# Another order of the last 64 tiles of each pass, closer attention steps, and both ends of the program

### What does this kernel compute?

```python
xn = layernorm(x)                            # x: 8 x 4096 x 2048
q, k, v = xn @ Wq, xn @ Wk, xn @ Wv          # 16 heads of 128, plus biases
qf, kf = elu(q) + 1, elu(k) + 1
# causal linear attention in chunks of 128 tokens, state carried from chunk to chunk
s = attention(qf, kf, v) @ Wo + bo           # "o"
f = (xn * ln_w + ln_b) @ ternary(W)          # "f": W rounded to -1, 0, 1 by its mean size
y = x + s * silu(f)
```

### What was edited?

After the 8 tiles of f's first block, the order of the 64 groups was 4 tiles of o, then f and o by turns (24 pairs), then 4 of o. It becomes o with an f behind four of every five o's; the first o tile stays group 8, and the fifth moves from group 13 to 15. The attention steps left over stand 3 instead of 4 half groups apart (the last output after half group 13 instead of 17). At the start the third block of x is requested once the first quarter of v's weights has landed, not the second, and the fourth block once the second has, not the third. At the end the last tile has bias times silu plus x made ahead of its matmuls, so two VectorE steps stand behind them; and SyncE issues its store.

```diff
 def fo_order():
-    turn = [(0, m, False) for m in range(8)] + [(0, m, True) for m in range(4)]
-    for j in range(24):
-        turn += [(1 + j // 8, j % 8, False), ((4 + j) // 8, (4 + j) % 8, True)]
-    return turn + [(3, m, True) for m in range(4, 8)]
+    turn = [(0, m, False) for m in range(8)]
+    nf = 8
+    for no in range(32):
+        turn.append((no // 8, no % 8, True))
+        while nf < 32 and nf - 8 < 4 * (no + 1) // 5:
+            turn.append((nf // 8, nf % 8, False))
+            nf += 1
+    return turn
...
-TAIL = {1: (27, 28, None), 3: (None, None, 28),
-        5: (28, 29, None), 7: (None, None, 29),
-        9: (29, 30, None), 11: (None, None, 30),
-        13: (30, 31, None), 15: (None, None, 31),
-        17: (31, None, None)}
+TAIL = {1: (27, 28, None), 2: (None, None, 28),
+        4: (28, 29, None), 5: (None, None, 29),
+        7: (29, 30, None), 8: (None, None, 30),
+        10: (30, 31, None), 11: (None, None, 31),
+        13: (31, None, None)}
...
+            sync.wait_ge(s_w[0][0], 16)
+            load_first(2)
             sync.wait_ge(s_w[0][1], 16)
-            load_first(2)
-            sync.wait_ge(s_w[0][2], 16)
             load_first(3)
...
+            last = NP * 32 - 1
+            sync.wait_ge(s_yd, last + 1)
+            sync.dma_start(out=y_out[S - 128:S, D - 512:D], in_=xy[last % 4]
+                           ).then_inc(s_yl, 16)
+            sync.wait_ge(s_yl, 16)
...
-            store_y(NP * 32 - 1)
             for i in range(4):
-                gpsimd.wait_ge(s_ys[i], 16 * (NP * 32 // 4))
+                gpsimd.wait_ge(s_ys[i], 16 * (NP * 32 // 4 - i // 3))
...
+            def evict_last_o(p, n, m):
+                j = (p * 4 + n) * 8 + m
+                k = p * 8 + 4 + n
+                vector.wait_ge(s_yd, j)
+                vector.wait_ge(s_silu, j + 1)
+                chained(vector.tensor_tensor(to[j % 2][:, :], brow[k % 2][:, :],
+                                             sg[m], ALU.mult))
+                vector.wait_ge(s_xr[j % 4], 16 * (j // 4 + 1))
+                chained(vector.tensor_tensor(xy[j % 4], to[j % 2][:, :], xy[j % 4],
+                                             ALU.add))
+                i = FO_STEP[n, m, True]
+                vector.wait_ge(s_mm, mm_group(p, i))
+                vector.tensor_tensor(to[j % 2][:, :], bank_of("g", p, i)[:, :],
+                                     sg[m], ALU.mult).then_inc(s_oev, 1)
+                vector.wait_ge(s_oev, j + 1)
+                vector.tensor_tensor(xy[j % 4], to[j % 2][:, :], xy[j % 4],
+                                     ALU.add).then_inc(s_yd, 1)
```

More of the change, by code:

```diff
@@ L445, in build_nc @@
         s_yd = sem("yd")
+        s_yl = sem("yl")
         s_kft = sem("kft")
@@ L1430, in _ @@
                         n, m, o = of_fo(i)
-                        if o:
+                        if o and (p, n, m) == (NP - 1, 3, 7):
+                            evict_last_o(p, n, m)
+                        elif o:
                             evict_o(p, n, m)
```

### What did one profiled run look like?

One profiled execution on the slowest core, in us unless ns is written; L12 is line 12 of the kernel. 1 busy time (PEld: TensorE's weight loads), 2 busy tenths in 40 slices (PEclk: granted clock), 3 DMA queues, 4 the chain that ended last, 5 costly groups with the idle time before them and its releaser, 6 DMA issues.

```text
span 2329.2 us, 45922 instructions; the slowest of 8 cores (2315.1 to 2329.2 us)
## 1 busy us (share of the span) xinstructions
PE 2276.5 (98%) x15242; PEld 1218.0 (52%) x15242; DVE 1363.0 (59%) x2734; ACT 710.2 (30%) x1252; POOL 848.8 (36%) x792
## 2 busy tenths in 40 slices
PE   5999999999999999999999999999999999999998
PEld 2445555444469455544448745554445955554443
DVE  5225777756663577655565367765556357775444
ACT  3135555324400444412220144432220034441000
POOL 0100000111148877400036877800014887740000
PEclk9999999999999999999999999999999999999999
DMA  8999677788855888979994798978996578775552
GB/s 205 190 228 207 137 179 186 174 233 221 184 102 99 122 129 127 161 169 242 227 186 65 107 126 128 131 170 222 231 212 121 87 111 110 110 147 140 157 155 81
DMA packets 270869, 368.06 MB, mean 158 GB/s; under 512 B 169776, under 2 KB 169776, under 8 KB 262448
## 3 DMA queue, kind: packets, MB, share of 16 engines
q0 software_dynamic: 67264, 163.61, 39.7%
q1 hardware_dynamic: 183936, 167.82, 31.1%
q10 hardware_dynamic: 19440, 33.69, 6.4%
HBM read 406.98 MB, written 50.33 MB: 196 GB/s over the span
## 4 chain that ended last, share of the span: by engine, by line
PE 92%; DMA 4%; DVE 1%; ACT 1%; issue 1%; POOL 0%; DVEq 0%; SPq 0%; ACTq 0%; POOLq 0%
PE pj L1501 43%; PE pj L1575 25%; PE pj L1568 10%; PE pj L1518 9%; DMA y<-xys 1%; PE px L1665 1%; ACT xys L841 1%; DMA ring<-w_v 1%; PE pa L1647 1%; DMA xln<-x 1%; PE po L1681 1%; PE po L1684 1%; DMA xys<-x 1%; DMA big<-otok 0%; PE px L1640 0%
## 5 line engine op out<-in xcount | busy, mean ns | idle before, releaser
L1501 PE MATMUL pj<-ring,big 128*128 128x512 bf16 x4992 | 1095.3, 381 | 14.1 <-DMA ring<-w_v 4.2
L1501 PEld LDWEIGHTS pj<-ring,big 128*128 128x128 f16 (+1 forms) x4992 | 487.4, 98 | 599.1 <-issue 27.9
L1575 PE MATMUL pj<-big,ring 128*128 128x512 f16 x2688 | 608.2, 379 | 6.0
L1575 PEld LDWEIGHTS pj<-big,ring 128*128 128x128 bf16 x2688 | 253.2, 98 | 290.4 <-issue 14.6
L755 POOL DMA_DIRECT2D y<-xys x128 | 69.7, 545 | 753.6 <-DVE xys L1375 725.5
L920 ACT ACTIVATE sgs<-tf 128x512 bf16<-128x512 f32 x128 | 80.6, 629 | 515.8 <-DVE tf L1353 477.8
L1518 PE MATMUL pj<-big,ring 128*128 128x512 f16 x1024 | 230.8, 379 | 0.0
L1568 PEld LDWEIGHTS pj<-ring,big 128*128 128x128 f16 x4032 | 225.6, 98 | 1.4
L1568 PE MATMUL pj<-ring,big 128*128 128x128 bf16 x4032 | 226.1, 219 | 0.0
L841 ACT COPY xys<-pj 128x512 f32<-128x512 f32 x144 | 84.2, 584 | 408.2 <-PE pj L1575 408.2
L1367 DVE TENSOR_TENSOR to<-pj,brow 128x512 f32<-128x512 f32 x128 | 88.3, 690 | 183.5 <-PE pj L1501 183.3
(11 more groups left out here) (124 smaller groups left out, 2110.8 us busy)
## 6 DMA issues: line engine op xcount, KB each, us to landing
ring<-w_qk POOLq DMA_DIRECT2D x192, 256.0 KB, 7.1
stg<-w_f SPq DMA_DIRECT2D x32, 1024.0 KB, 7.6
xys<-x ACTq DMA_DIRECT2D x128, 256.0 KB, 6.0
y<-xys POOLq DMA_DIRECT2D x128, 256.0 KB, 6.1
xln<-x SPq DMA_DIRECT2D x28, 1024.0 KB, 8.6
ring<-wscf SPq DMA_DIRECT2D x48, 512.0 KB, 7.7
ring<-wsco SPq DMA_DIRECT2D x40, 512.0 KB, 7.7
ring<-w_vq POOLq DMA_DIRECT2D x72, 256.0 KB, 7.4
```

The source lines that it names most:

```text
L1501: last = tensor.matmul(bank[:, :], src(k, m), ring[c % 3][:, k * 512:(k + 1) * 512], start=(k == 0), stop=(k == NT - 1))
L1575: last = tensor.matmul(bank[:, :], weights(k), tokens(k, 0, 512), start=(k == 0 and fresh), stop=(k == 7), skip_group_check=add_on or k0 > ...
```

### What were the times without the change?

| | |
|---|---|
| time, median of 3 runs | 2330.57 us (2329.24 to 2579.12) |
| the profiled execution's own time | 2330.7 us |
| span, slowest core (core 1) | 2329.2 us |
| spans of the 8 cores | 2316.1, 2329.2, 2325.1, 2315.9, 2315.1, 2321.6, 2327.3, 2316.7 us |
| busy, core 1: TensorE, VectorE, GpSimd, ScalarE | 2276.5, 1363.0, 848.8, 710.2 us |
| chain that ended last | PE 92%, DMA 4%, the rest 4% |

### Faster or slower?

Run time went up by 1.3%.

The changed kernel is slower: 1.0132 times the time before, interval 1.0085 to 1.0179.

A forecast was written before the change was run, and what follows sets the result against it. TensorE was taken to bound the kernel, busy 2276.5 of 2329.2 us, so only its gaps could be won. Terms of -4, -4, -1.5 and -2 us made -12 us on core 1: 2318 us, 8 times in 10 within 2309 to 2329.

The forecast's parts named there:

- a sum of gaps that close: Whole kernel, core 1: TensorE's gaps in passes, start and end shrink by 12 us together, to about 2318 us.
- the waits for the attention outputs go: Passes 2 to 4: first o tiles' 4.1 us wait for transposes of the last attention outputs should go, -4 us, core 1.
- the 4 us wait of the first pass goes: First pass: TensorE's 4.0 us wait for VectorE's f tile, behind a y store and x load, should go, -4 us.
- the start gains 1.5 us: Start: x's third block loads some 3 us sooner against a 4.2 us wait, the weights' last quarters later: -1.5 us.
- the end gains 2 us: End: one 0.70 us VectorE step with its gap and GpSimd's 1 us of issuing drop out: -2 us.
- The strongest way to be slower: Each pass: buffers return after 7 or 8 groups, slow stores stall TensorE some 4 us: 2340 us; no separate chance given.

The follow-up runs named there:

- the run with the layer-norm steps moved: Changed kernel, new order and early weights kept, next pass's layer-norm steps moved 0 to 2 groups to follow f tiles: 2346.4, 2350.6 and 2355.6 us, ratio 1.0096.

### Why was the prediction wrong?

The main cause: in the second and third pass of the new order the next pass's first weights are requested some 7 us sooner, while the DMA transpose of a block of the next x is still under way, and on some cores the transfers then slow down, until a load of x takes 26.7 us and stores of y 25 to 35 us (the trace of the slowest core), x comes late, and VectorE and then TensorE stand, for 14.55 us at the longest. Three comparisons show it. With the old order put back alone the kernel took 2325 and 2326 us instead of 2350 to 2373. With the new order kept, a fifth buffer for x and y and the weights requested behind group 51 as before, it took 2317 to 2325 us; the same with the early request took 2351 to 2369. And in the old order, with the layer-norm steps, loads and DMA transposes of the next x moved two groups towards the weights, it took 2337 to 2358 us. A smaller part is the shorter round of the four buffers for x and y, by itself in the first pass, which has no DMA transposes of x: all eight cores wait 2.4 to 6.2 us there where none did, none does with the old order, and with a fifth buffer it is at most 2.3 us.

- *Predicted: 2318 us, 2309 to 2329, by a sum of gaps that close.* Measured: 2350 to 2373 us, 1.0132 times the time before. The step that failed is the sum itself: it held only waits that the trace before showed, and took every transfer that showed no wait as unmoved. The order of the tiles also sets when a block of weights is done with, and so when the next is requested: o's third block ended with group 49 instead of 51. In the trace 15.1 us between transpose and request became 7.7 (11.6 at the longest wait, where the transpose itself took 37.6 us), and on the four cores that lost most, the weights took 30 to 32 us to land instead of 11 to 13.
- *Predicted: the waits for the attention outputs go, -4 us on the slowest core.* They went on all cores (1.6 to 4.1 us). Right.
- *Predicted: the 4 us wait of the first pass goes, as the fifth o tile now stands 7 groups behind the first instead of 5.* It went on the four cores that had it. But the first pass gained nothing: some 50 us later every core now waits 2.4 to 6.2 us for the next pass's normed x, behind an o tile whose x came late; on core 2 the store before that x took 28.4 us. The step took a store's 18.28 us as the longest, and in the third pass one took 35.1.
- *Predicted: the start gains 1.5 us.* TensorE's waits in the first 70 us were 27.0 us before and 27.7 after, mean of the cores, and undoing the start left 2355 to 2371 us: no gain. The wait for the third block of x (2.5 to 5.3 us on each core) did go, but the wait for the first weights rose, on core 2 from 5.2 to 8.8 us: with the DMA engines busy 0.87 to 0.89 of the first 70 us there, the earlier x was paid for by the weights.
- *Predicted: the end gains 2 us.* From the next-to-last o tile's first VectorE step to the end of the span it was 12.9 us before and 9.5 after, so 3.4 us: right, undersized.
- *The strongest way to be slower, as predicted: denser o tiles bring a buffer round after 7 or 8 groups instead of 8, slow stores stall TensorE by 4 us a pass, 2340 us.* In the first pass it came as priced (2.4 to 6.2 us on each core). In the second and third the place was right, buffers that wait for stores and loads; the cause and the size were not. A fifth buffer alone, which brings a buffer round after 9 groups, left 2351 to 2369 us. What was priced as constant, a store's 18 us, is what changed. With the late request, the fifth buffer took the kernel from a mean of 2334.5 us to 2319.3.

The Trainium skill says in "Trainium Kernel Development and Optimization", Key Constraints, that transfers issued from SyncE, ScalarE and GpSimd all run on the same 16 DMA engines and interleave. The trace agrees: a transpose issued by SyncE and weights requested by GpSimd held up stores of GpSimd and loads of ScalarE alike (28 GB/s with all engines busy).

What inside the DMA engines slows down is not settled. The trace shows only where the time went: in the 10 us at 28 GB/s the 256-byte packets of the transpose's queue held nearly all of it, each some 0.40 us instead of 0.04. In the old order a further transpose starts 5.1 us behind the same weights and costs nothing, so not every overlap does; and the same program on eight cores lost up to 16.9 us on one core and nothing on another at that point.

### What carries over to other kernels?

Before reordering work, list what each finished block sets free, and what is then requested: a transfer that showed no wait can become the longest one by moving 7 us. Where an order change disappoints, put the requests back to their old moments first, and only then add buffers; here, in the new order, a fifth buffer alone was worth nothing, and 15 us once the requests were apart.

### What did the runs show of the hardware?

- All 16 DMA engines of a core can be busy and move 28 GB/s over 10 us, where the same core moved 223 GB/s just before.
- A DMA transpose of 128 x 2048 two-byte elements (0.52 MB) took 15.5 and 18.1 us to land beside other transfers before and 37.6 us in the meeting, some 34, 29 and 14 GB/s. It kept SyncE issuing for 6.5 us (before, second pass), 14.5 us (in the meeting) and 24.5 us (in the run with the layer-norm steps moved), while the loads behind it in that queue waited. The Trainium skill's "DMA: Bandwidth & Descriptors", Latency and other measured facts, gives 261 GB/s for a DMA transpose with a non-contiguous middle dimension, measured on one kernel; these transposes, among other transfers, stayed far below it.
- A wait costs more than its length: behind the 14.55 us wait the granted clock was 0.55 from 1750 to 1760 us (the 1.2 GHz level for most of it), and 8 matmuls took 3.57 us, where the last 554 before the change (core 1) took 119.73 us, 0.45 against 0.22 us each.
